# Four argument banks in group 0, a scan for the token count, and scatters placed between masks

## The edit

- Group 0's arguments go through four banks (0, 1, 6, 7) in place of two. The score ring has three banks from the main loop's lead on, where it had five until group 1.
- Scores lead by four pairs, and step 4 does an extra pair, which makes five.
- The count over token tiles is one scan on VectorE (with one sum before it) in place of four shifted sums and copies on GpSimd, and its table is laid out by expert first.
- The values are taken earlier, the rank matmuls stand one pair earlier, and routing and shares two and three units earlier.
- Sixteen scatters stand ahead of the main loop in place of twelve; the others are placed singly, the last three in steps 18 and 20. The first rows of the experts are turned in step 21 in place of 20.
- The turned shares go between the last score pairs of group 0, in place of behind its maxima.

```diff
-LEAD = 5
+FIRST_LEAD, EXTRA_AT = 4, (4,)
-FIRST_ROWS_AT = PAIRS + 2
+FIRST_ROWS_AT = PAIRS + 3
-FIRST_RING, SECOND_RING, USUAL_RING, LAST_RING = (2, 3, 0, 1, 4, 5), (2, 3, 4, 6, 7), (2, 3, 4), (2, 3)
-LAST_P_BANKS = (0, 1, 4, 6)
+FIRST_RING, USUAL_RING, LAST_RING = (2, 3, 0, 1, 4, 5), (2, 3, 4), (2, 3)
+FIRST_P_BANKS, LAST_P_BANKS = (0, 1, 6, 7), (0, 1, 4, 6)
-GATE_STEPS, ROUTE_STEPS, SHARE_STEPS = 9, 9, 5
-TAKE_V_AT, ROUTE_PE_AT, ROUTE_AT, SHARES_AT = 9, 7, 17, 27
+GATE_STEPS, ROUTE_STEPS, SHARE_STEPS = 11, 9, 5
+TAKE_V_AT, ROUTE_PE_AT, ROUTE_AT, SHARES_AT = 0, 6, 15, 24
-SCATTERS_FIRST = 12
-SCATTER_AT = {0: 1, 2: 1, 4: 1, 5: 2, 6: 2, 7: 2, 8: 2, 9: 2, 10: 2, 11: 2, 12: 2, 13: 1}
-COMB_BANK = (5, 0, 1, 5)
+SCATTERS_FIRST = 16
+SCATTER_AT = {1: 1, 3: 1, 5: 1, 6: 1, 7: 1, 8: 1, 9: 1, 10: 1, 11: 1, 12: 1, 13: 1, 14: 1, 16: 1, PAIRS: 2, PAIRS + 2: 1}
+COMB_AT = {15: (0, 1), 17: (2, 3)}
...
         def p_bank(n, u):
-            return bank[LAST_P_BANKS[u % 4]] if n == NG - 1 else bank[u % 2]
+            if n in (0, NG - 1):
+                return bank[(LAST_P_BANKS if n else FIRST_P_BANKS)[u % 4]]
+            return bank[u % 2]
...
-            link(pool.tensor_tensor(taken[:, 0], first_one, second_one, ALU.add))
-            at = 0
-            for reach in (1, 2, 4, 8):
-                pool.tensor_copy(taken[:, 1 - at, 0:reach, :], taken[:, at, 0:reach, :])
-                ins = pool.tensor_tensor(taken[:, 1 - at, reach:NTB, :], taken[:, at, reach:NTB, :],
-                                         taken[:, at, 0:NTB - reach, :], ALU.add)
-                at = 1 - at
-                link(ins)
-            link(pool.tensor_tensor(taken[:, 1], first_one, second_one, ALU.add))
-            pool.sem_inc(prefixed, 1)
...
+                if step == 12:
+                    dve.wait_ge(ones_placed, 1)
+                    dve.wait_ge(tables_made, 1)
+                    return own_step(dve.tensor_tensor(taken[:, 1].rearrange("p e i -> p i e"), first_one, second_one, ALU.add))
+                dve.tensor_tensor_scan(taken[:, 0].rearrange("p e i -> p (e i)"), carry[:, :, :].rearrange("p e i -> p (e i)"),
+                                       taken[:, 1].rearrange("p e i -> p (e i)"), 0.0, ALU.mult, ALU.add).then_inc(prefixed, 1)
...
-                if n + p:
+                if n:
                     pe.wait_ge(exp_done, n * UNITS + 2 * p)
+                elif p > 1:
+                    pe.wait_ge(exp_done, 2 * p - 2)
...
                 score_pair(0, k)
+                for i in COMB_AT.get(k, ()):
+                    turn_comb(i)
             turn_maxima(0)
-            for i in range(3):
-                turn_comb(i)
-            for k in range(LEAD):
+            for k in range(FIRST_LEAD):
                 score_pair(1, k)
-                if k == 2:
-                    turn_comb(3)
```

More of the change, by code:

```diff
@@ L188, with _scores @@
 WORK = _work()
[L191 to L197, removed]
+def _scores():
+    todo = [(m, k) for m in range(1, NG) for k in range(PAIRS)]
+    at, todo = {None: todo[:FIRST_LEAD]}, todo[FIRST_LEAD:]
+    for q in range(LAST_AT):
+        n = 2 if q in EXTRA_AT else 1
+        at[q], todo = todo[:n], todo[n:]
+    return at
+SCORES_AT = _scores()
+RING = [("s", 0, u) for u in range(UNITS)] + [("max", 0)] + [("s", 1, u) for u in range(2 * FIRST_LEAD)]
 for _q in range(LAST_AT + 2):
-    _s = score_pair_at(_q)
-    if _s:
-        RING += [("s", _s[0], 2 * _s[1]), ("s", _s[0], 2 * _s[1] + 1)]
+    for _m, _k in SCORES_AT.get(_q, ()):
+        RING += [("s", _m, 2 * _k), ("s", _m, 2 * _k + 1)]
     RING += [_w for _w in WORK[_q] if _w[0] in ("x", "out", "max", "q", "qr", "bias", "turn", "project")]
@@ L204 @@
 assert len(RING_AT) == len(RING)
-FIRST_RING, SECOND_RING, USUAL_RING, LAST_RING = (2, 3, 0, 1, 4, 5), (2, 3, 4, 6, 7), (2, 3, 4), (2, 3)
-USUAL_FROM = RING_AT[("s",) + score_pair_at(PAIRS)[:1] + (2 * score_pair_at(PAIRS)[1],)]
-LAST_P_BANKS = (0, 1, 4, 6)
+FIRST_RING, USUAL_RING, LAST_RING = (2, 3, 0, 1, 4, 5), (2, 3, 4), (2, 3)
+FIRST_P_BANKS, LAST_P_BANKS = (0, 1, 6, 7), (0, 1, 4, 6)
 RING_BANK, RING_BEFORE, RING_LAST = [], [], {}
 for _r in range(len(RING)):
-    _banks = FIRST_RING if _r < UNITS else SECOND_RING if _r < USUAL_FROM else USUAL_RING
+    _banks = FIRST_RING if _r < UNITS else USUAL_RING
     if _r >= RING_AT["bias", 0]:
@@ L295, in attention_and_experts @@
         tile_no = sb("tile_no", [P, TILES])
-        taken = sb("taken", [P, 2, NTB, E])
+        taken = sb("taken", [P, 2, E, NTB])
+        carry = sb("carry", [P, E, NTB])
         full = sb("full", [P, E, NTB])
@@ L631, in _ @@
             pool.memset(upto[:, :, :], 1.0)
+            pool.memset(carry[:, :, 1:NTB], 1.0)
+            pool.memset(carry[:, :, 0:1], 0.0)
             link(pool.memset(later[:, :], -1.0))
@@ L656, in _ @@
             pool.tensor_tensor(b3_bo[:, :], pkc("b3", E), pkc("bo", E), ALU.add).then_inc(bias_row, 1)
-            first_one, second_one = gtmp[:, 1], gtmp[:, 2]
-            pool.wait_ge(ones_placed, 1)
-            link(pool.tensor_tensor(taken[:, 0], first_one, second_one, ALU.add))
-            at = 0
-            for reach in (1, 2, 4, 8):
-                pool.tensor_copy(taken[:, 1 - at, 0:reach, :], taken[:, at, 0:reach, :])
-                ins = pool.tensor_tensor(taken[:, 1 - at, reach:NTB, :], taken[:, at, reach:NTB, :],
-                                         taken[:, at, 0:NTB - reach, :], ALU.add)
-                at = 1 - at
-                link(ins)
-            link(pool.tensor_tensor(taken[:, 1], first_one, second_one, ALU.add))
-            pool.sem_inc(prefixed, 1)
             pool.wait_ge(rows_placed, 1)
@@ L782, in keep_comb @@
                 act.wait_ge(comb_turned, i + 1)
-                nc.scalar.copy(comb_t[:, 512 * i:512 * (i + 1)], bank[COMB_BANK[i]][0:E, :]).then_inc(comb_kept, 1)
+                nc.scalar.copy(comb_t[:, 512 * i:512 * (i + 1)], bank[6 + i % 2][0:E, :]).then_inc(comb_kept, 1)
+            for i in range(4):
+                keep_comb(i)
             act.wait_ge(mrow_done, 1)
@@ L788, in _ @@
                     .then_inc(m_loaded, 16)
-            for i in range(4):
-                keep_comb(i)
             act.wait_ge(q_stored[0], 16 * len(PRODUCTS))
@@ L1070, in choose @@
                     return own_step(dve.tensor_reduce(gcol[:, 4, :], eq, AX_X, ALU.max))
-                dve.tensor_tensor(second_one, eq, col(4), ALU.is_equal).then_inc(ones_placed, 1)
+                if step == 11:
+                    ins = dve.tensor_tensor(second_one, eq, col(4), ALU.is_equal)
+                    ins.then_inc(ones_placed, 1)
+                    return 0
+                if step == 12:
[4 more added lines that the diff above has]
+                                       taken[:, 1].rearrange("p e i -> p (e i)"), 0.0, ALU.mult, ALU.add).then_inc(prefixed, 1)
                 return 0
@@ L1103, in shares @@
                 return 0
-            rank, count = up_bank[:, 0:NTB * E].rearrange("p (i e) -> p i e", e=E), down_bank[:, 0:E]
+            rank, count = up_bank[:, 0:NTB * E].rearrange("p (e i) -> p i e", e=E), down_bank[:, 0:E]
             def route(step, last):
@@ L1167, in _ @@
                         expert_factor(j)
-                if score_pair_at(q):
-                    m, k = score_pair_at(q)
+                for m, k in SCORES_AT.get(q, ()):
                     for u in (2 * k, 2 * k + 1):
@@ L1242, in prob_pair @@
                     pe.wait_ge(minus_first, 16)
-                    pe.wait_ge(comb_kept, 3)
+                    pe.wait_ge(comb_kept, 4)
                 if p == 0:
                     pe.wait_ge(m_loaded, 16 * 2 * PARTS * (n + 1))
-                if n + p:
+                if n:
                     pe.wait_ge(exp_done, n * UNITS + 2 * p)
+                elif p > 1:
+                    pe.wait_ge(exp_done, 2 * p - 2)
                 pieces = len(P_UNITS[2 * p])
@@ L1280, in pv @@
                 x = 0 if s < 3 else 1
[L1281 to L1285, removed]
+                if s in (0, 3) and 2 * n + x:
+                    pe.wait_ge(o_copied, 2 * n + x)
                 pe.wait_ge(exp_done, n * UNITS + STEP_LAST_UNIT[s] + 1)
@@ L1312, in expert_up @@
                 pe.wait_ge(r_free, RING_AT["x", j // BATCH] + 1)
-                if j == 0:
-                    pe.wait_ge(r_free, USUAL_FROM)
                 if j:
@@ L1346, in turn_comb @@
                     pe.wait_ge(bias_row, 1)
-                if i == 3:
-                    pe.wait_ge(comb_kept, 1)
+                if i > 1:
+                    pe.wait_ge(comb_kept, i - 1)
                 for j in range(4):
-                    mm = pe.transpose(bank[COMB_BANK[i]][0:E, P * j:P * (j + 1)], comb[:, :, 4 * i + j], ident)
+                    mm = pe.transpose(bank[6 + i % 2][0:E, P * j:P * (j + 1)], comb[:, :, 4 * i + j], ident)
                 mm.then_inc(comb_turned, 1)
@@ L1442, in _ @@
                     pe.wait_ge(v_made, 4)
```

(16 more changed lines are left out.)

## The program it belongs to

```python
xn = layernorm(x)
scores = einsum('bhtd,bhsd->bhts', rope(q), rope(k)) / sqrt(8)
probs = softmax(where(causal, scores, -inf))
attn = einsum('bhts,bhsd->bhtd', probs, v)
gout = xn @ Wg.T
topv, topi = top_k(gout, 2)
w = softmax(topv)
comb = einsum('tke,tk->te', one_hot(topi, 8), w)
h = silu(xn @ W1[e] + b1[e]) * (xn @ W2[e] + b2[e])
out = x + attn @ Wo + bo + einsum('eth,te->th', h @ W3[e] + b3[e], comb)
```

## Baseline

| what | value |
|---|---|
| median of 3 runs | 364.14 us (363.69 to 364.15) |
| profiled execution, its own time | 359.3 us |
| profiled execution, span | 357.6 us |
| mean granted TensorE clock | 0.905 |
| PE busy | 291.2 us (81%) |
| DVE busy | 290.4 us (81%) |
| ACT busy | 224.9 us (63%) |
| POOL busy | 180.8 us (51%) |

### Its profile

How to read it: one execution, slowest core, us unless ns; L and a number is a source line. 1 busy time by engine, 2 the same in 40 slices (tenths; PEclk the granted TensorE clock), 3 DMA queues, 4 the chain that set the end, 5 groups by cost and what they waited for, 6 DMA issues and landing times.

```text
span 357.6 us, 7816 instructions
## 1 busy us (share of the span) xinstructions
PE 291.2 (81%) x2315; PEld 142.8 (40%) x2315; DVE 290.4 (81%) x972; ACT 224.9 (63%) x499; POOL 180.8 (51%) x282
## 2 busy tenths in 40 slices
PE   0896432878867998998999899989998999889984
PEld 0462200212222444544454445535553555345432
DVE  3788899776999899989998988899889988712692
ACT  1564000356548876887688778876887778873770
POOL 9200307647772244766486547654866486642010
PEclk9995555557999999999999999999999999995899
DMA  8997321421127440835174426342643231008122
GB/s 242 255 187 204 97 82 45 107 87 46 55 81 216 121 115 15 224 100 146 50 199 116 119 71 196 107 127 57 192 123 116 72 104 59 27 12 218 26 59 59
DMA packets 39008, 40.54 MB, mean 113 GB/s; under 512 B 4949, under 2 KB 29013, under 8 KB 38839
## 3 DMA queue, kind: packets, MB, share of 16 engines
q1 hardware_dynamic: 36455, 35.29, 37.5%
q0 software_dynamic: 2272, 4.67, 4.0%
q10 hardware_dynamic: 240, 0.08, 0.2%
HBM read 27.61 MB, written 12.23 MB: 111 GB/s over the span
## 4 chain that ended last, share of the span: by engine, by line
PE 55%; DVE 19%; ACT 9%; issue 8%; POOL 6%; DMA 1%; DVEq 0%; POOLq 0%; ACTq 0%
PE bank L1295 12%; PE bank L1320 11%; PE bank L1254 9%; ACT pt L716 7%; PE bank L1220 6%; POOL rows_by_expert L604 5%; PE bank L1338 4%; DVE mx_a L846 4%; DVE junk L843 4%; DVE xs L917 2%; PE bank L1305 2%; DVE pt L843 1%; DMA xs<-in_x 1%; PE bank L1357 1%; PE bank L1274 1%
## 5 line engine op out<-in xcount | busy, mean ns | idle before, releaser
L716 ACT ACTIVATE pt<-bank 128x512 f32<-128x512 f32 x288 | 156.3, 596 | 62.1 <-PE bank L1254 46.6
L843 DVE CUSTOM_DVE_ANT_0 junk<-bank,cn 128x128 f32<-128x128 f32 (+2 forms) x224 | 97.3, 487 | 5.8 <-PE bank L1220 4.6
L846 DVE TENSOR_REDUCE mx_a<-bank 128x1 f32<-128x512 f32 x128 | 82.5, 682 | 8.5 <-PE bank L1220 7.6
L1295 PE MATMUL bank<-pt,vt 128*32 128x512 f32 (+3 forms) x768 | 81.8, 516 | 3.1 <-POOL pt L587 1.2
L1220 PE MATMUL bank<-ks,qs 48*128 48x512 bf16 (+3 forms) x384 | 61.5, 361 | 20.2 <-DVE mx_a L846 14.1
L587 POOL TENSOR_SCALAR_AFFINE_SELECT pt<-pt 128x512 f32<-128x512 f32 x64 | 40.7, 648 | 73.0 <-ACT pt L716 72.3
L1254 PE MATMUL bank<-qs,ks 51*128 51x512 bf16 (+3 forms) x336 | 51.0, 341 | 13.8 <-ACT pt L716 12.4
L597 POOL TENSOR_TENSOR h_part<-th,wv 128x256 f32<-128x256 f32 x39 | 28.2, 724 | 37.0 <-ACT th L735 36.7
L1320 PE MATMUL bank<-xg_t,w_up 128*128 128x128 f32 x312 | 45.1, 288 | 0.0
L611 POOL DMA_INDIRECT outputs_by_token<-y,xg x39 | 39.2, 1006 | 6.0 <-issue 5.6
L1254 PEld LDWEIGHTS bank<-qs,ks 51*128 51x128 bf16 x336 | 13.0, 94 | 72.6 <-ACT pt L716 61.2
(11 more groups left out here) (147 smaller groups left out, 292.0 us busy)
## 6 DMA issues: line engine op xcount, KB each, us to landing
w_up<-in_wa SPq DMA_DIRECT2D x39, 258.0 KB, 2.7
w_down<-in_wd SPq DMA_DIRECT2D x39, 128.0 KB, 2.5
q_rows<-q_part SPq DMA_DIRECT2D x12, 256.0 KB, 4.9
qs<-q_rows SPq DMA_DIRECT2D x14, 192.0 KB
xg<-rows_by_expert SPq DMA_DIRECT2D x13, 193.5 KB, 3.3
rows_by_expert<-blank SPq DMA_DIRECT2D x3, 645.0 KB, 16.1
cn<-in_const SPq DMA_DIRECT2D x1, 1796.0 KB, 10.5
ks<-k_rows SPq DMA_DIRECT2D x14, 96.0 KB
```

What stands on the lines that cost most here:

```text
L716: nc.scalar.activation(pt[:, g % 4, at:at + 512], p_bank(n, u)[:, :], ACT.Exp).then_inc(exp_done, 1)
L843: ins = dve.tensor_tensor_reduce(left[:, c:c + w], src, cnc("mask")[:, 512 - w:512], 1.0, MASKED, ALU.add, ALU.max, dst)
L846: ins = dve.tensor_reduce(dst, src, AX_X, ALU.max)
L1295: mm = pe.matmul(o_bank[32 * h:32 * (h + 1), t0 - 512 * x:t0 - 512 * x + w], vt[:, n, j, :], pt[:, (n * STEPS + s) % 4, at:at + w], start= ...
```

## A guess before measuring

VectorE was taken to come nearest to setting the pace between 62 and 112 us. The terms summed as 364.1 - 4.7 + 0.6 + 1 = 361.0 us, range 357.5 to 364.5.

## On the chip

New time over old: 1.0253, so slower.

The changed kernel takes 371.75 us (median of 4 runs, 368.75 to 374.08) against 363.91 us (4 runs, 363.6 to 364.15): 7.8 us slower, where 361.0 us was forecast. The ratio to the kernel before is 1.0253, 95% interval 1.0194 to 1.0313. This and all later ratios compare undisturbed runs only; the quotient of the two medians is 1.0215 here. The profiled execution took 372.85 us, its span is 371.1 us, and its mean granted clock is 0.852, against 0.905 in the profile before.

A forecast was written before the change was run, and what follows sets the result against it.

The forecast's parts named there:

- 4.7 of the 7.2 us in which VectorE idles: From 60 to 90 us, four argument banks and the turned shares remove 4.7 us of VectorE's idle time; 2.5 stay.
- only some of the idle time: From 60 to 90 us, the three-bank score ring and the maxima's round trip keep 2.5 of VectorE's 7.2 us idle.
- the counter-case: Smaller score ring starves VectorE at half clock and first-rows stall comes in full: about 365.5 us; slower had chance 0.10.
- 0.50 until 84 us: TensorE runs at 0.50 of its clock until about 84 us, read from the profile before the change.
- 2 us late, of which VectorE feels 1: At the experts' first rows, a stall of about 2 us; VectorE, with three filled banks, feels about 1.
- The chain: From group 1's second pair's exponentials: mask 0.7, scatter 1.0, load issue 1.6, load about 3, making 6 us.
- The count on VectorE was to cost 0.6 us: The count leaves GpSimd; a sum and a scan of 128 elements on busy VectorE give back an estimated 0.6 us.
- routing to come 2 us sooner: With the count off GpSimd, whose last add ended at 41.8 us, the rows are placed about 2 us sooner.
- the shares to close a gap: The turned shares leave the gap between the scores of groups 0 and 1; part of the 4.7 us gain.

## Review

### Why the prediction was wrong

The kernel became 7.8 us slower (371.75 against 363.91 us), and 3.1 us faster was forecast. Two parts of the change cause it. (The ratios are to the kernel before; a step comes when its first exponential starts.) The first is the split of the accumulator banks in group 0, four for arguments and three for scores in place of two and five. Put alone into the kernel before it made the ratio 1.0207, and taken alone out of the changed kernel it brought the ratio from 1.0253 to 1.0122. The second is that the last scatters of token rows stand behind the masks of steps 14 to 19: with them moved to steps 9 to 13 alone the ratio was 1.0156, and steps 21 to 24 took 6.7 us in place of 10.6. With both undone the kernel took 360.2 us, ratio 0.9957 (0.9914 to 0.9999). The intervals with one of the two undone (1.0036 to 1.0208 and 1.0073 to 1.0240) still meet that of the changed kernel (1.0194 to 1.0313); with both undone it is clear of it, and so the cause rests on that run and on the steps of the profiles.

Point by point:

- **Four argument banks and the moved shares were to remove 4.7 of the 7.2 us in which VectorE idles.** This step failed and carries the sign. Between 60 and 90 us VectorE was busy 22.4 us, against 22.8 before. VectorE was taken to set the pace, and its idle time was put down to ScalarE's exponentials holding TensorE back. But in the same 30 us of the kernel before TensorE, at its half clock, was busy 22.7 us, as long as VectorE, and in the changed kernel it was busy 18.2 of the 20 us from 80 to 100. The banks for its running ahead were taken from the scores. With the score ring alone cut to three banks, two argument banks kept, steps 0 to 17 took 35.5 us; with four argument banks as well, 35.6, and 35.2 in the kernel before. The argument banks gave nothing.
- **The three-bank score ring was to keep only some of the idle time.** It was booked as a smaller gain. Only the counter-case, of 365.5 us at a chance of 0.10, let it starve VectorE at the half clock with the stall in full; it named both causes and was still 6 us short. The ring is a cost of its own. A pair takes two banks, so with three the next pair waits until the first unit of this one is read. At half clock the scores take 0.61 us and the hand-overs 0.15 before and 0.12 behind them, VectorE has one unit of 0.6 left, and idles 0.28 in each pair: 1.57 us a pair in place of 1.22. At full clock, where a pair takes 0.39 us, 0.07 us of idle time is left and a pair takes 1.36. In the kernel before, the ring alone cost a ratio of 1.0114, and 2.6 us by step 17 in its profile, where the whole split cost 1.0207 and 4.1 us; whether the four argument banks cost the rest stays open. With the clock rising at nearly the same time (83.3 and 85.4 us), the changed kernel with banks as before reached step 17 3.5 us and step 21 4.4 us sooner than the one with the split kept and the scatters early (111.0 us against 115.5).
- **The clock was taken to rise as before, without a word on it.** The forecast read 0.50 until 84 us from the profile and didn't ask what the change does to it. In the profile of the changed kernel it rose at 100.8 us, worth 3.5 us by step 21. The change does not force it: the kernel with the scatters moved runs the same program up to step 8 and rose at 85.4. Of the changed kernel's four runs two had a mean clock of 0.852 and 0.853 and took 372.9 and 374.1 us, two had 0.870 and 0.874 and took 370.6 and 368.8. Why the rise comes late in some is open. When 14 matmuls whose product nobody reads were put between the scores of the lead and of the first three steps, the clock rose at 73.3 us and the profile reached step 21 7.3 us sooner, though doing more; but over four runs that kernel took 369.2 us, ratio 1.0292, so no gain shows in the whole. The Trainium skill, TensorE: Matmul & The Clock Gate, section "A second HAM failure mode: psum-queue depth-cycling", says that cycling through accumulator banks with short idle gaps between groups of matmuls makes the clock swing between its levels. The gaps are in this trace, 0.96 us in each pair; whether they alone delay the rise, no run here shows.
- **The first rows were to come 2 us late, of which VectorE feels 1.** The chain was right: from the exponentials of step 19 (done at 116.2 us) over mask, scatter (117.1), load (119.7) to the turn (122.6) it took 6.4 us, where 6 were forecast (the terms given for it add up to 6.3). Its price was mis-sized: 4.0 us between steps 21 and 24, not 1. TensorE reached the turn 5.0 us after those exponentials, where 3.5 to 4 were forecast, and waited only 1.3 us, but ScalarE idled 2.9 us, and the clock was at half from 114.4 to 128.1 us, so that the first expert's matmuls ran at half speed too. In the three profiles with the late scatters this fall of the clock lasted 13.7, 13.7 and 10.2 us; in three of the four others that show it, 3.4 us, and 6.8 in the fourth. In the first three it began 2.9 to 6.8 us before TensorE's wait, so the wait did not start it; that the wait prolongs it is suggested by these seven profiles and not tested apart.
- **The count on VectorE was to cost 0.6 us, routing to come 2 us sooner, the shares to close a gap.** The sum of these helps, as forecast, but routing was mis-sized. The first scatter was issued at 53.21 us against 54.00, 0.8 sooner and not 2 (53.2 to 54.3 in the five profiles with the earlier routing, 54.0 to 55.4 in the three without). The sum and the scan took 0.36 and 0.42 us on VectorE. Step 0 came 0.5 us sooner in the changed kernel and 1.3 in the one with both faults undone, which reached step 21 2.1 us before the kernel before.

By steps the profiles add up as follows. By step 21: the bank split +4.4, the late clock +3.5, the rest of the change -1.5, together +6.4 us. Then +4.0 us for the first rows with the longer fall of the clock there, and 1.3 + 1.2 us for two later falls: 12.8 us at the last exponential. The medians differ by less, 7.8 us, since the profile of the kernel before was a quick execution (359.3 us against a median of 363.9) and that of the changed kernel a slightly slow one (372.9 against 371.8).

### What to carry to other kernels

Banks given to one stage are taken from another: before moving them, compute for the stage that loses them how long its producer takes, with the hand-overs, at the clock it really has there, and whether the consumer has enough work left in the remaining banks. With units filled in pairs, three banks are little more than one pair deep. An engine that works through a list in order should get its last producer's work before the first consumer's step less the whole latency of the transfers; spreading it evenly is no good if the tail then stands behind a late wait.

### What the runs showed that was not expected

Added work made a stretch shorter in one profile: with 14 spare matmuls of 128x128x128 between 64 and 76 us the clock rose at 73.3 us and not at 100.8, though over four runs the ratio did not fall. One and the same kernel varies by this clock: in 26 runs of the kernel before, the mean clock went from 0.876 to 0.907 and the time from 366.2 down to 357.2 us. And all profiles but that of the kernel before showed a fall of the clock that began between 107.5 and 116.1 us and lasted 3.4 to 13.7 us. Where it lasted 3.4 and nothing waited for the first rows, steps 21 to 24 took 6.4 to 7.6 us, against 6.7 without a fall.
